# Another order of the same calls on five queues, and another assignment of four PSUM banks

## The chip, the core and the metric

One core of a Trainium2 chip runs the kernel: TensorE (matmuls), VectorE, ScalarE, GpSimd, and SyncE, whose queue issues the DMA. Each engine executes its own list of instructions in order and waits on semaphores that the others raise. The metric is device microseconds of one execution.

## The reference

Sixteen images of 32 x 32 pixels with 128 channels go through two layers in fp32.

```
# layer 0
perceived = depthwise_conv_3x3(x, 3 filters per channel) + b_perc
hid  = gelu(w_up1 @ perceived + b_up1);  h = x + w_up2 @ hid + b_up2
q, k, v = h @ w_qkv + b_qkv
y    = h + softmax over the 3x3 neighbours(q.k * scale) . v
# layer 1
xn   = group_norm(y, 8 groups) * gamma + beta
q, k, v = xn @ Wq + bq, xn @ Wk + bk, xn @ Wv + bv        # 1024 pixels
out  = xn + (softmax(q k^T * scale) v) @ Wp + bp          # 1024 x 1024 scores an image
```

## The kernel before

**Stages.** The images run through a software pipeline. A turn `it` works on four of them: full attention of a = it, local attention, group norm and the first projections of layer 1 of b = it + 1, convolution, `up2` and q, k, v of layer 0 of c = it + 2, and loading and transforming d = it + 3. Each engine's block has three lists of calls written out by hand, `fill_program` (until the pipeline is full), `turn_program(it)` for it = 1 to 12, and `drain_program` (the last three images). In these lists the order of calls is the order of the engine's instructions. `turn_program` is one text for all turns, with a, b, c, d for the images.

**Arithmetic.** fp32 matmuls are three reduced passes of a high and a low part (`mm3`, lines 522 to 524): ScalarE writes the high part (`g_hi`, `h_hi`, `xn_hi`, `qq_hi`, `kk_hi`), GpSimd or VectorE the low one (`g_lo`, `h_lo`, `xn_lo` on GpSimd at line 1423, `qq_lo`, `kk_lo` on VectorE at line 1749). The index behind the image is a half (0, 1), a quarter, a tile of 128 queries (0 to 7), or a unit of the convolution (0 to 5).

**Full attention.** `scores(a, t)` fills a score tile in PSUM, `ps_s` and `ps_t` in turn; `row_max` (VectorE, 1845) reads it; `exp` (ScalarE, 1074) writes 128 x 1024 exponentials `e`, SP's `move_out` (408) writes them to DRAM in blocks, `move_in` (413) reads them back with keys on the partitions, and `et_turn` (VectorE, 1855) transposes 32 x 32 blocks into `et`. `values(a, j)` (TensorE, 689) multiplies two tiles of `et`, `a_part` (ScalarE, 1090) copies the result, `output_projection(a, k)` (658) projects half an image, VectorE's `output` (1863, 1868) scales and adds, SP's `store` (399) writes 256 KB. SP's `load_x` (383) is four DMAs. An `exp(n, t)` waits for more than its scores:

```
                act.wait_ge(*max1_ready.after(n, t))
                act.wait_ge(*written[t % 2].after(n, t // 2 - 1))
                act.wait_ge(*et_ready.after(n, t - 2 if t == TILES - 1 or by_pe(n, t + 1) else t - 3))
```

so exp(a,7) needs et_turn(a,5), and exp(a,5) needs et_turn(a,2).

**The others on the way.** `v(c, k)` (581) is read by `v_half` (VectorE, 1754, `v_tok`), `qq` and `kk` (522 to 524 on `xn`) by `qq_hi_half` and `kk_hi_half` (ScalarE, 1048 and 1054), `conv` by `take` (ScalarE, 971) and VectorE's `end_row` (1734), `up2` by `h_half` (VectorE, 1742), `vv` (648) by `vv_half` (ScalarE, 1061), local attention by `local_mask_max`, `halo_turn`, `y_half`. `gelu` (983) of image c needs the last `end_row`.

**PSUM.** Apart from the two score tiles TensorE writes into four work banks. `FILL_PLAN`, `BANK_PLAN` and `DRAIN_PLAN` list their uses in TensorE's order, as (call, index, [image,] bank), in which `as`, `at`, `av` are local scores, probabilities and values, `gn` group_moments, `pv` values, `pj` output_projection. `bank_free` finds the use before in the same bank and makes TensorE wait until that one has been read:

```
    before = USES[:USES.index((user, x, m, bank))]
    found = [(u, y, k) for u, y, k, b in before if b == bank]
```

Of the kernel before, what the change touches and what calls it, by code (L numbers as in the profile page):

```python
# [32 lines left out]
class Count:  # L33
# [14 lines left out]
    ("as", 0, 2), ("as", 1, 0), ("conv", 0, 1), ("as", 2, 0), ("conv", 1, 1), ("at", 0, 3), ("conv", 2, 0),  # L48
    ("as", 3, 1), ("conv", 3, 2), ("at", 1, 3), ("at", 2, 1), ("conv", 4, 0), ("conv", 5, 3), ("at", 3, 2),
    ("av", 0, 1), ("av", 1, 3), ("pv", 0, 0), ("up2", 0, 2), ("gn", 0, 0), ("pv", 1, 3), ("k", 0, 1), ("v", 0, 0),  # L50
    ("qq", 0, 3), ("pj", 0, 1), ("kk", 0, 2), ("pv", 2, 0), ("up2", 1, 1), ("kk", 1, 0), ("q", 0, 2), ("qq", 1, 3),
    ("v", 1, 1), ("vv", 0, 1), ("k", 1, 0), ("pv", 3, 2), ("q", 1, 0), ("vv", 1, 3), ("pj", 1, 2),
]
FILL_PLAN = [
    ("conv", 0, 0, 1), ("conv", 1, 0, 3), ("conv", 2, 0, 0), ("conv", 3, 0, 1), ("conv", 4, 0, 1), ("conv", 5, 0, 3),
    ("conv", 0, 1, 3), ("conv", 1, 1, 0), ("up2", 0, 0, 1), ("conv", 2, 1, 3), ("v", 0, 0, 1), ("up2", 1, 0, 2),
    ("k", 0, 0, 3), ("q", 0, 0, 1), ("conv", 3, 1, 2), ("k", 1, 0, 0), ("q", 1, 0, 1), ("as", 0, 0, 0),
    ("as", 1, 0, 3), ("as", 2, 0, 2), ("conv", 4, 1, 1), ("as", 3, 0, 3), ("at", 0, 0, 0), ("conv", 5, 1, 2),
    ("at", 1, 0, 0), ("v", 1, 0, 3), ("at", 2, 0, 3), ("av", 0, 0, 1), ("at", 3, 0, 3), ("av", 1, 0, 2),
    ("up2", 0, 1, 1), ("gn", 0, 0, 0), ("up2", 1, 1, 0), ("k", 0, 1, 1), ("q", 0, 1, 3), ("qq", 0, 0, 0),  # L60
    ("kk", 0, 0, 1), ("kk", 1, 0, 2), ("vv", 0, 0, 3), ("q", 1, 1, 0), ("qq", 1, 0, 1), ("k", 1, 1, 0),
    ("v", 0, 1, 2), ("as", 0, 1, 3), ("as", 1, 1, 1), ("as", 2, 1, 0), ("vv", 1, 0, 1), ("conv", 0, 2, 3),
    ("conv", 1, 2, 1), ("at", 0, 1, 2), ("conv", 2, 2, 0), ("conv", 3, 2, 3), ("at", 1, 1, 0), ("as", 3, 1, 1),
    ("at", 2, 1, 2), ("conv", 4, 2, 0), ("v", 1, 1, 3), ("at", 3, 1, 2), ("conv", 5, 2, 1), ("av", 0, 1, 3),
    ("av", 1, 1, 1), ("pv", 0, 0, 0), ("gn", 0, 1, 1), ("up2", 0, 2, 3), ("pv", 1, 0, 1), ("kk", 0, 1, 2),
    ("qq", 0, 1, 3), ("qq", 1, 1, 0), ("pv", 2, 0, 1), ("pj", 0, 0, 3), ("kk", 1, 1, 0), ("up2", 1, 2, 2),
    ("k", 0, 2, 3), ("q", 0, 2, 0), ("v", 0, 2, 2), ("v", 1, 2, 3), ("vv", 0, 1, 1), ("pv", 3, 0, 0), ("k", 1, 2, 2),
    ("q", 1, 2, 3), ("vv", 1, 1, 1), ("pj", 1, 0, 0),
# [3 lines left out]
    ("as", 0, 14, 1), ("as", 1, 14, 3), ("as", 2, 14, 0), ("conv", 0, 15, 2), ("conv", 1, 15, 1), ("as", 3, 14, 2),  # L72
    ("at", 0, 14, 1), ("conv", 2, 15, 3), ("conv", 3, 15, 0), ("at", 1, 14, 3), ("at", 2, 14, 2), ("conv", 4, 15, 0),
    ("av", 0, 14, 1), ("at", 3, 14, 2), ("conv", 5, 15, 3), ("av", 1, 14, 2), ("pv", 0, 13, 3), ("gn", 0, 14, 2),
    ("up2", 0, 15, 1), ("pv", 1, 13, 0), ("qq", 0, 14, 1), ("kk", 0, 14, 2), ("k", 0, 15, 0), ("qq", 1, 14, 3),
    ("q", 0, 15, 1), ("kk", 1, 14, 2), ("v", 0, 15, 0), ("up2", 1, 15, 1), ("pj", 0, 13, 1), ("q", 1, 15, 2),
    ("k", 1, 15, 0), ("as", 0, 15, 1), ("as", 1, 15, 0), ("as", 2, 15, 2), ("pv", 2, 13, 1), ("as", 3, 15, 3),
    ("at", 0, 15, 0), ("pv", 3, 13, 2), ("at", 1, 15, 2), ("pj", 1, 13, 3), ("v", 1, 15, 0), ("at", 2, 15, 1),
    ("vv", 0, 14, 3), ("av", 0, 15, 2), ("at", 3, 15, 1), ("vv", 1, 14, 2), ("av", 1, 15, 1), ("gn", 0, 15, 3),
    ("pv", 0, 14, 1), ("kk", 0, 15, 2), ("qq", 0, 15, 1), ("kk", 1, 15, 3), ("pv", 1, 14, 0), ("pj", 0, 14, 2),  # L80
    ("qq", 1, 15, 1), ("pv", 2, 14, 2), ("pv", 3, 14, 1), ("vv", 0, 15, 1), ("pj", 1, 14, 0), ("vv", 1, 15, 1),
    ("pv", 0, 15, 0), ("pv", 1, 15, 3), ("pj", 0, 15, 2), ("pv", 2, 15, 0), ("pv", 3, 15, 1), ("pj", 1, 15, 1),
# [41 lines left out]
def conv_seq_kernel(nc, ins, out):  # L124
    ctx = ExitStack()
    with ctx:  # L126
# [250 lines left out]
        def _(sp):  # L377
# [38 lines left out]
            def fill_program():  # L416
                load_x(1)
                load_x(2)
                move_out(0, 0)
                move_out(0, 1)  # L420
                move_in(0, 0)
                move_out(0, 2)
                move_in(0, 1)
                move_out(0, 3)
                move_in(0, 2)
                move_out(0, 4)
                move_in(0, 3)
                move_out(0, 5)
                move_in(0, 4)
                move_out(0, 6)  # L430
                move_in(0, 5)
                load_x(3)
                move_out(0, 7)
                move_in(0, 6)
                move_in(0, 7)
                store(0, 0)
                store(0, 1)

            def turn_program(it):
# [6 lines left out]
                move_out(a, 3)  # L446
                move_in(a, 2)
# [6 lines left out]
                load_x(d)  # L454
                move_out(a, 7)
                move_in(a, 6)
                move_in(a, 7)
                store(a, 0)
                store(a, 1)

            def drain_program():
# [16 lines left out]
                move_out(B - 2, 0)  # L478
                store(B - 3, 0)
                move_out(B - 2, 1)  # L480
# [4 lines left out]
                move_in(B - 2, 2)  # L485
                move_out(B - 2, 4)
                move_in(B - 2, 3)
                store(B - 3, 1)
# [18 lines left out]
                move_in(B - 1, 4)  # L507
                move_in(B - 1, 5)
                store(B - 2, 1)
# [8 lines left out]
        def _(te):  # L518
# [197 lines left out]
            def fill_program():  # L716
                fold(0)
                fold(1)
                conv(0, 0)
# [3 lines left out]
                make_weights()  # L723
# [7 lines left out]
                up2(0, 1)  # L731
                k(0, 0)
                q(0, 0)
# [4 lines left out]
                local_scores(0, 1)  # L738
                local_scores(0, 2)
                conv(1, 4)  # L740
                local_scores(0, 3)
                local_probs_t(0, 0)
                conv(1, 5)
                local_probs_t(0, 1)
                v(0, 1)
                local_probs_t(0, 2)
                local_values(0, 0)
                local_probs_t(0, 3)
                local_values(0, 1)
                up2(1, 0)  # L750
                group_moments(0)
                up2(1, 1)
                k(1, 0)
                q(1, 0)
                qq(0, 0)
                kk(0, 0)
                kk(0, 1)
                vv(0, 0)
                q(1, 1)
                qq(0, 1)  # L760
                scores(0, 0)
                k(1, 1)
                scores(0, 1)
                v(1, 0)
                local_scores(1, 0)
                local_scores(1, 1)
                scores(0, 2)
                local_scores(1, 2)
                vv(0, 1)
                scores(0, 3)  # L770
                conv(2, 0)
                conv(2, 1)
                local_probs_t(1, 0)
                conv(2, 2)
                conv(2, 3)
                local_probs_t(1, 1)
                local_scores(1, 3)
                scores(0, 4)
                local_probs_t(1, 2)
                scores(0, 5)  # L780
                conv(2, 4)
                v(1, 1)
# [1436 lines left out]
```

## Time and profile before

| | |
|---|---|
| median of 3 runs | 995.69 us (994.65 to 995.78) |
| profiled execution | span 992.4 us, with some 3.3 us around it against that median |
| TensorE matmuls busy | 949.7 us (96%), 5572 |
| VectorE, ScalarE, GpSimd busy | 790.2 (80%), 614.0 (62%), 358.9 (36%) |
| fill, first turn, twelfth turn's end | 0 to 152.41, 152.41 to 210.82, 852.23 us |
| a turn, from the third on | 58.2 us |
| granted TensorE clock | 0.97 in the fill, 1.00 in turns, 0.98 in the drain |

A share of busy time is an average over the three phases; whether a call can move without loss is read from the stage in which it stands, from what an engine waited for last there.

### The profile page before, as it was taken

Reading aid. Unit: us, or ns where it says so; the run is one execution under the profiler, and the core shown is the slowest. Engines: PE = TensorE matmul, PEld = TensorE weight load, DVE = VectorE, ACT = ScalarE, POOL = GpSimd, SP = SyncE. Lnnn points to the kernel's source line nnn. Section 1 sums busy time; section 2 is a strip of 40 time slices with the busy share of each in tenths; the row PEclk is TensorE's granted clock in tenths of the full one; section 3 lists DMA queues with packets and bytes.
Section 4 is the critical chain, followed back from the end, with each engine's and each line's share of the span. In section 5 each row is a group of like instructions: output and inputs, shape, how many; then the busy total and the mean of one; then the engine's idle time right before and its main releaser. Section 6 shows DMA issues by size and latency. Waiting matters only on the chain. (4 is left out here: it accounts for less than half of the span.)

```text
span 992.4 us, 18592 instructions
## 1 busy us (share of the span) xinstructions
PE 949.7 (96%) x5572; PEld 846.4 (85%) x5572; DVE 790.2 (80%) x1594; ACT 614.0 (62%) x1252; POOL 358.9 (36%) x334
## 2 busy tenths in 40 slices
PE   4978999999999999999999999999999999999977
PEld 4967989888898988989898898989889898988766
DVE  6777977878787887978788787878879787898862
ACT  2576747666575675756667575666757466677432
POOL 4626143351514435152443515244351523431101
PEclk9999999999999999999999999999999999999999
DMA  5101654645466464646646455663746567356663
GB/s 98 23 0 44 192 138 160 183 138 178 113 219 157 140 182 136 185 118 212 169 130 178 135 189 128 201 180 116 190 126 191 137 190 188 119 170 216 189 221 96
DMA packets 170305, 150.71 MB, mean 152 GB/s; under 512 B 71584, under 2 KB 154016, under 8 KB 170272
## 3 DMA queue, kind: packets, MB, share of 16 engines
q1 hardware_dynamic: 169424, 149.90, 53.2%
q10 hardware_dynamic: 848, 0.39, 0.2%
q8 instruction: 18, 0.29, 0.1%
q14 instruction: 15, 0.12, 0.0%
HBM read 75.82 MB, written 74.45 MB: 151 GB/s over the span
## 5 line engine op out<-in xcount | busy, mean ns | idle before, releaser
L689 PE MATMUL work<-et,vv_t 128*128 128x256 f32 x1024 | 233.2, 381 | 0.0
L689 PEld LDWEIGHTS work<-et,vv_t 128*128 128x128 f32 x1024 | 192.1, 190 | 26.2
L1423 POOL TENSOR_TENSOR g_lo<-u,g_hi 128x512 fp32r<-128x512 f32 x60 | 76.4, 1285 | 304.9 <-ACT g_hi L988 304.9
L522 PE MATMUL work<-t_lo,wc_hi 128*128 128x256 f32 x576 | 170.5, 296 | 6.9 <-DVE wc_lo L1671 5.1
L1855 DVE STREAM_TRANSPOSE et<-e_by_keys 128x1024 f32<-128x1024 f32 x126 | 155.7, 1236 | 11.4 <-DMA e_by_keys<-e_blocks 10.4
L524 PE MATMUL work<-t_hi,wc_hi 128*128 128x256 f32 x576 | 163.1, 283 | 0.0
L523 PE MATMUL work<-t_hi,wc_lo 128*128 128x256 f32 x576 | 162.7, 283 | 0.0
L522 PEld LDWEIGHTS work<-t_lo,wc_hi 128*128 128x128 f32 x576 | 110.1, 191 | 8.8 <-issue 7.8
L523 PEld LDWEIGHTS work<-t_hi,wc_lo 128*128 128x128 f32 x576 | 110.2, 191 | 0.7
L524 PEld LDWEIGHTS work<-t_hi,wc_hi 128*128 128x128 f32 x576 | 109.6, 190 | 0.0
L1074 ACT ACTIVATE e<-ps_t,nm 128x1024 f32<-128x1024 f32 x63 | 70.2, 1114 | 47.0 <-DVE et L1855 35.7
L1845 DVE TENSOR_REDUCE nm<-ps_t 128x1 f32<-128x1024 f32 x64 | 77.4, 1209 | 19.3 <-PE ps_t L524 19.2
L1423 POOL TENSOR_TENSOR t_lo<-t_f,t_hi 128x512 fp32r<-128x512 f32 x48 | 67.6, 1430 | 34.1 <-ACT t_hi L962 34.1
L1845 DVE TENSOR_REDUCE nm<-ps_s 128x1 f32<-128x1024 f32 x64 | 77.2, 1207 | 3.1 <-PE ps_s L524 2.9
L1090 ACT ACTIVATE a_all<-work 128x256 f32<-128x256 f32 x64 | 40.0, 629 | 61.6 <-PE work L689 61.6
L1074 ACT ACTIVATE e<-ps_s,nm 128x1024 f32<-128x1024 f32 x63 | 69.8, 1108 | 11.6 <-DVE rec L1863 6.9
L1026 ACT ACTIVATE pn<-p,rec 128x192 f32<-128x192 f32 x128 | 51.2, 447 | 35.6 <-DVE pt L1786 19.6
L1477 POOL TENSOR_TENSOR r_tok<-vv_t,bp_row 128x512 f32<-128x512 f32 x32 | 41.2, 1289 | 70.6 <-DMA out<-r_tok 70.5
L1423 POOL TENSOR_TENSOR h_lo<-h,h_hi 128x512 fp32r<-128x512 f32 x32 | 41.3, 1291 | 67.1 <-ACT h_hi L995 67.1
L1742 DVE SCALAR_TENSOR_TENSOR h<-work,cols,xp 128x512 f32<-128x512 f32 x30 | 22.5, 750 | 47.3 <-PE work L524 47.3
L522 PE MATMUL ps_t<-kk_lo,qq_hi 128*128 128x512 f32 x128 | 56.7, 443 | 1.8 <-ACT e L1074 1.8
L1017 ACT ACTIVATE p<-p,nm 128x204 f32<-128x204 f32 x128 | 57.9, 456 | 0.8 <-DVE nm L1770 0.7
(185 smaller groups left out, 2278.3 us busy)
## 6 DMA issues: line engine op xcount, KB each, us to landing
e_blocks<-e SPq DMA_DIRECT2D x126, 512.0 KB, 3.2
e_by_keys<-e_blocks SPq DMA_DIRECT2D x126, 512.0 KB, 4.5
x_in<-in_x SPq DMA_DIRECT2D x64, 128.0 KB, 5.2
out<-r_tok SPq DMA_DIRECT2D x32, 256.0 KB, 4.0
w_up_t<-in_L_conv_w_up SPq DMA_DIRECT2D x1, 384.0 KB, 4.5
const<-in_const ACTq DMA_DIRECT2D x1, 166.0 KB, 5.3
y<-in_L_conv_w_up ACTq DMA_DIRECT2D x1, 128.0 KB, 5.2
y<-in_L_conv_w_qkv SPq DMA_DIRECT2D x1, 128.0 KB, 4.4
```

The lines of the kernel that those rows point to most:

```text
L522: te.matmul(dst, wh, xl, start=first, stop=False)
L523: te.matmul(dst, wl, xh, start=False, stop=False)
L524: return te.matmul(dst, wh, xh, start=False, stop=last)
L689: mm = te.matmul(bank("pv", j, n)[:, 0:256], vv_t[:, kt, :], et[:, kt, pixels_], start=kt == 0, stop=kt == TILES - 1)
L1017: ins_ = act.activation(tile, tile, ACT.Exp, bias=nm0[:, t:t + 1], scale=-1.0, accum_out=sum0[:, t:t + 1])
L1026: ins_ = act.activation(pn[:, u, :].rearrange("p (r w) -> p r w", r=6), p0[:, 2 * (j % 2) + u, :, 1:1 + W], ACT.Copy, scale=rec0[:, t:t + 1])
L1074: act.activation(e[t % 2][:, :].rearrange("p (a b i) -> p b a i", a=4, b=TILES), score_tile(n, t)[:, :].rearrange("p (b a i) -> p b a i", ...
L1090: act.activation(pixels_, bank("pv", j, n)[:, 0:256].rearrange("p (t q i) -> p t q i", t=2, q=4), ACT.Copy) \
L1423: return pool.tensor_tensor(dst, full, hi, ALU.subtract)
L1477: pool.tensor_tensor(r_tok[:, :, :], vv_t[:, four, :], bp_row[:, :].rearrange("p (a c) -> p a c", a=1) .broadcast_to([128, 4, 128]), ALU.a ...
L1845: dve.tensor_reduce(nm1[:, t:t + 1], score_tile(n, t)[:, :], AX.X, ALU.max, negate=True) \
L1855: dve.transpose(et[:, :, t * 128:(t + 1) * 128].rearrange("p b (q j) -> p q b j", q=4), e_by_keys[t % 2][:, :].rearrange("p (q b j) -> p q ...
```

## The change

Nothing is added and nothing removed: every engine makes the same calls with the same operands. What differs is the order of the calls in the fill, turn and drain lists of all five queues, and the bank of most uses. Of the bank tables these are the lines of the turn on which kk(b,0) and q(c,1) stand:

```diff
-    ("qq", 0, 3), ("pj", 0, 1), ("kk", 0, 2), ("pv", 2, 0), ("up2", 1, 1), ("kk", 1, 0), ("q", 0, 2), ("qq", 1, 3),
-    ("v", 1, 1), ("vv", 0, 1), ("k", 1, 0), ("pv", 3, 2), ("q", 1, 0), ("vv", 1, 3), ("pj", 1, 2),
...
+    ("conv", 5, 0, 2), ("av", 1, 0), ("pv", 0, 1), ("gn", 0, 0), ("up2", 0, 2), ("pv", 1, 3), ("v", 0, 2), ("k", 0, 1),
+    ("qq", 0, 0), ("kk", 0, 2), ("pj", 0, 3), ("pv", 2, 1), ("kk", 1, 2), ("up2", 1, 0), ("q", 0, 3), ("qq", 1, 2),
+    ("v", 1, 1), ("vv", 0, 3), ("pv", 3, 0), ("q", 1, 1), ("vv", 1, 2), ("k", 1, 0), ("pj", 1, 3),
```

TensorE's list of a turn from its second third on:

```diff
+                scores(a, 6)
                 conv(c, 5)
-                local_probs_t(b, 3)
-                local_values(b, 0)
-                scores(a, 6)
                 local_values(b, 1)
+                scores(a, 7)
                 values(a, 0)
-                scores(a, 7)
+                group_moments(b)
                 up2(c, 0)
-                group_moments(b)
                 values(a, 1)
+                v(c, 0)
                 k(c, 0)
-                v(c, 0)
                 qq(b, 0)
+                kk(b, 0)
                 output_projection(a, 0)
-                kk(b, 0)
                 values(a, 2)
+                kk(b, 1)
                 up2(c, 1)
-                kk(b, 1)
                 q(c, 0)
                 qq(b, 1)
+                scores(b, 0)
                 v(c, 1)
-                scores(b, 0)
                 vv(b, 0)
-                k(c, 1)
                 values(a, 3)
                 q(c, 1)
                 vv(b, 1)
+                k(c, 1)
                 output_projection(a, 1)
```

In the fill, TensorE's make_weights moves from behind conv(0,3) to ahead of conv(0,0), q(1,0) ahead of up2(1,1), and on GpSimd h_lo(1,0) ahead of g_lo(1,3). In the drain, vv(15,0) moves from bank 1 to bank 3, and values(15,0) from behind scores(15,7) to between scores(15,5) and scores(15,6).

On ScalarE, in the second half of the first turn, the rows from the first h_hi of image c on read before:

```order
L995 ACTIVATE h_hi<-h 128x512
L988 ACTIVATE g_hi<-u 128x512
L1043 ACTIVATE xn_hi<-y 128x512
L1090 ACTIVATE a_all<-work 128x2x4x32
L988 ACTIVATE g_hi<-u 128x512
L1010 ACTIVATE kp<-work,cols 128x16x32
L1074 ACTIVATE e,sum<-ps_t,nm 128x8x4x32
L1048 ACTIVATE qq_hi<-work,cols 128x512
L1054 ACTIVATE kk_hi<-work,cols 128x512
L1043 ACTIVATE xn_hi<-y 128x512
L1090 ACTIVATE a_all<-work 128x2x4x32
L1054 ACTIVATE kk_hi<-work,cols 128x512
```

and after, from the same h_hi on:

```order
L995 ACTIVATE h_hi<-h 128x512
L1090 ACTIVATE a_all<-work 128x2x4x32
L988 ACTIVATE g_hi<-u 128x512
L1043 ACTIVATE xn_hi<-y 128x512
L1090 ACTIVATE a_all<-work 128x2x4x32
L1010 ACTIVATE kp<-work,cols 128x16x32
L1043 ACTIVATE xn_hi<-y 128x512
L1054 ACTIVATE kk_hi<-work,cols 128x512
L1074 ACTIVATE e,sum<-ps_t,nm 128x8x4x32
L1048 ACTIVATE qq_hi<-work,cols 128x512
L1090 ACTIVATE a_all<-work 128x2x4x32
L1054 ACTIVATE kk_hi<-work,cols 128x512
```

The exp on `ps_t`, which is exp(a,7), stood ahead of qq_hi and the first kk_hi; now the second xn_hi and the first kk_hi stand ahead of it.

On VectorE, at the end of the same turn, before, from h_half(c,1) on (`et` are tiles 6 and 7, `xp` is x_turn, `v_tok` v_half(c,1), `nm` row_max(b,0)):

```order
L1742 SCALAR_TENSOR_TENSOR h<-work,cols,xp 128x512
L1855 STREAM_TRANSPOSE et<-e_by_keys 128x4x8x32
L1749 SCALAR_TENSOR_TENSOR kk_lo<-work,cols,kk_hi 128x512
L1754 TENSOR_TENSOR v_tok<-work,bv_row 128x512
L1855 STREAM_TRANSPOSE et<-e_by_keys 128x4x8x32
L1596 STREAM_TRANSPOSE xp<-x_in 128x16x32 x2
L1749 SCALAR_TENSOR_TENSOR qq_lo<-work,cols,qq_hi 128x512
L1845 TENSOR_REDUCE nm<-ps_s 128x1
L1602 SCALAR_TENSOR_TENSOR d_54<-xp 128x256
```

and after:

```order
L1742 SCALAR_TENSOR_TENSOR h<-work,cols,xp 128x512
L1855 STREAM_TRANSPOSE et<-e_by_keys 128x4x8x32 x2
L1749 SCALAR_TENSOR_TENSOR qq_lo<-work,cols,qq_hi 128x512
L1596 STREAM_TRANSPOSE xp<-x_in 128x16x32 x2
L1845 TENSOR_REDUCE nm<-ps_s 128x1
L1754 TENSOR_TENSOR v_tok<-work,bv_row 128x512
L1612 SCALAR_TENSOR_TENSOR t_f<-d_53 128x8x32 x2
```

v_half(c,1) stood ahead of the last et_turn; now it stands behind it, behind qq_lo, both x_turn and row_max.

On SP's queue, the end of a turn before, from the move_in of tile 5 on:

```order
L413 DMA e_by_keys<-e_blocks 128x1024
L383 DMA x_in<-in_x 32x32x32 x4
L408 DMA e_blocks<-e 128x4x256
L413 DMA e_by_keys<-e_blocks 128x1024 x2
L399 DMA out<-r_tok 128x4x128 x2
```

and after, from the last move_out on:

```order
L408 DMA e_blocks<-e 128x4x256
L413 DMA e_by_keys<-e_blocks 128x1024
L399 DMA out<-r_tok 128x4x128
L413 DMA e_by_keys<-e_blocks 128x1024
L399 DMA out<-r_tok 128x4x128
```

load_x stood ahead of the last move_out; now it is four tiles earlier, behind move_out(a,3) and ahead of move_in(a,2), and the first store stands ahead of the last move_in.

## Rows read from the trace of the kernel before

**Rows 1.** The profile's page: its first line:

```profile
span 992.4 us, 18592 instructions
```

**Rows 2.** Windows: fill, one turn, drain; columns: stretch, length, each engine's busy us:

```profile
0.00:152.41 152.41, 128.64 (x767) 114.32 (x767) 116.40 (x225) 86.67 (x173) 68.42 (x73) 0.97 0.33 80
...
502.83:561.07 58.24, 57.86 (x348) 51.99 (x346) 48.13 (x99) 37.55 (x78) 22.07 (x21) 1.00 0.58 162
...
852.23:992.40 140.17, 126.47 (x681) 108.40 (x679) 98.16 (x197) 76.85 (x157) 26.32 (x22) 0.98 0.58 179
```

**Rows 3.** Timeline of TensorE in the fill: start, length, operation, idle time before:

```profile
80.46 0.79 PE L522 MATMUL work<-g_lo,w_hi 128*128 128x512 f32 x1 [2.37 <-POOL g_lo L1423]
...
83.18 0.45 PE L522 MATMUL work<-h_lo,w_hi 128*128 128x512 f32 x1
```

**Rows 4.** Timeline of TensorE in the drain:

```profile
959.31 0.63 PE L648 MATMUL work<-const,y 128*128 128x128 f32 x4 [3.41 <-ACT a_all L1090]
...
967.46 0.47 PE L522 MATMUL ps_t<-kk_lo,qq_hi 128*128 128x512 f32 x1 [1.82 <-ACT e L1074]
```

**Rows 5.** Timeline of TensorE in turn 7 (a = 7, b = 8, c = 9):

```profile
529.24 0.71 PE L617 MATMUL work<-pt,v_tok 128*128 128x160 f32 x4
...
542.82 0.49 PE L522 MATMUL work<-xn_lo,w_hi 128*128 128x512 f32 x1 [0.38 <-POOL xn_lo L1423]
...
543.62 1.05 PE L658 MATMUL work<-w_vp,a_all 128*128 128x128 f32 x8
...
544.43 0.47 PE L522 MATMUL work<-xn_lo,w_hi 128*128 128x512 f32 x1
...
554.88 0.48 PE L522 MATMUL work<-h_lo,w_hi 128*128 128x512 f32 x1
...
555.66 3.61 PE L689 MATMUL work<-et,vv_t 128*128 128x256 f32 x16
...
558.92 0.59 PE L522 MATMUL work<-h_lo,w_hi 128*128 128x512 f32 x1
```

**Rows 6.** Timeline of ScalarE in turn 7:

```profile
529.48 1.33 ACT L983 ACTIVATE u<-u,cols 128x512 f32<-128x512 f32 x2
...
534.39 1.12 ACT L1074 ACTIVATE e<-ps_s,nm 128x1024 f32<-128x1024 f32 x1
...
543.53 1.11 ACT L1074 ACTIVATE e<-ps_t,nm 128x1024 f32<-128x1024 f32 x1 [0.66 <-DVE et L1855]
...
545.40 0.69 ACT L1054 ACTIVATE kk_hi<-work,cols 128x512 fp32r<-128x512 f32 x1
...
545.99 0.62 ACT L1043 ACTIVATE xn_hi<-y 128x512 fp32r<-128x512 f32 x1
```

**Rows 7.** Timeline of SyncE's queue in turn 7:

```profile
544.76 0.39 SPq L408 DMA_DIRECT2D e_blocks<-e  x1
...
548.54 0.40 SPq L399 DMA_DIRECT2D out<-r_tok  x1
```

**Rows 8.** DMA landings: move_in at 547.9, move_in at 900.3 (drain), move_out at 544.8:

```profile
DMA to landing us min/median/max: 4.8/4.8/4.8
...
DMA to landing us min/median/max: 4.0/4.0/4.0
...
DMA to landing us min/median/max: 3.2/3.2/3.2
```

**Rows 9.** Timeline of VectorE in turn 7:

```profile
543.34 0.65 DVE L1754 TENSOR_TENSOR v_tok<-work,bv_row 128x512 f32<-128x512 f32 x1
...
553.84 1.23 DVE L1855 STREAM_TRANSPOSE et<-e_by_keys 128x1024 f32<-128x1024 f32 x1
...
555.00 1.26 DVE L1596 STREAM_TRANSPOSE xp<-x_in 128x512 f32<-128x512 f32 x2
...
557.16 0.75 DVE L1749 SCALAR_TENSOR_TENSOR qq_lo<-work,cols,qq_hi 128x512 fp32r<-128x512 f32 x1 [0.90 <-ACT qq_hi L1048]
...
557.83 1.21 DVE L1845 TENSOR_REDUCE nm<-ps_s 128x1 f32<-128x1024 f32 x1
```

## What the change does to the time: a prediction

> **What bounds the kernel now.** First the span and the windows by phase [rows 1, 2]. The span is 992.4 us; the median of the runs, 995.69, leaves 3.3 us around it, and every sum below is made on the span with that 3.3 added, which gives 995.7. The fill ends at 152.41, the drain starts at 852.23, and between them lie twelve turns of about 58.24. In the turn shown TensorE is busy for 57.86 of 58.24 us at a granted clock of 1.00, so a turn is TensorE's own work plus 0.38, and no order of the same calls can bring it under 57.86: over twelve turns at most 4.6 us are to be had there. The fill has 152.41 - 128.64 = 23.8 us in which TensorE does nothing, the drain 140.17 - 126.47 = 13.7 (the last 4 behind its last matmul). So the change can gain only at the two ends, while any new wait in a turn counts twelve times.
>
> Next TensorE's own rows, for what ended its idle times: the 0.38 of a turn is qq(b,0) waiting for GpSimd's xn_lo [rows 5]; one of the fill is up2(1,1) waiting 2.37 for g_lo, with slower matmuls behind it [rows 3]; in the drain vv(15,0) waits 3.41 for a_part and scores(15,7) 1.82 for exp [rows 4]. Last the other engines in the same turn, to see how late each would be in the new order [rows 6 to 9].
>
> **The change, part by part: the turn.**
>
> *What goes.* up2(c,0) now stands behind group_moments(b), so the group norm, xn_hi and xn_lo have one up2 more to finish in, some 1.6 us (twice the three matmuls of a half image from 542.82 to 543.62 [rows 5]) against a wait of 0.38: -0.38.
>
> *Chain A, to kk(b,0).* The new bank table gives kk(b,0) bank 2, whose user before it is v(c,0). So kk(b,0) waits for v_half(c,0) on VectorE, and that now stands directly behind et_turn(a,5). What et_turn(a,5) waits for starts at the end of conv(c,5): the last end_row, four gelu, exp(a,6), move_out(a,6), move_in(a,5). From the first gelu to exp(a,6) it took 4.91 (529.48 to 534.39 [rows 6]); from an exp to the issue of its move_out 1.23 (543.53 to 544.76 [rows 6, 7]), and 0.4 for that issue; the landing of a read 4.0 to 4.8 [rows 8]. With end_row and its hand-over (0.8), et_turn (1.2) and v_half (0.65 [rows 9]) the chain is 13.2 to 14.0 long. TensorE's work between the end of conv(c,5) and kk(b,0) is in the new order local_values(b,1), scores(a,7), values(a,0), group_moments(b), up2(c,0), values(a,1), v(c,0), k(c,0) and qq(b,0); now all but the last run without a gap from 529.24 to 542.44 (0.38 ahead of 542.82), and qq takes 0.80: 14.0 [rows 5]. So the chain is as long as its cover. Down to nothing is possible; 0.7 is, where exp(a,5), which needs et_turn(a,2), holds the gelus back. Taken 0.2 for the six hand-overs that the sum leaves out. Everything on TensorE stands behind it.
>
> *Chain B, to values(a,3).* exp(a,7) stood ahead of qq_hi(b,0) and kk_hi(b,0) on ScalarE; now kk_hi(b,0) is ahead of it. So the last block of exponentials can't start before kk(b,0) is done, however early its scores are. From the start of kk(b,0): 0.97 to kk_hi (544.43 to 545.40), 0.59 until ScalarE takes the next (545.40 to 545.99), the same 1.23 from exp to the issue of move_out(a,7), 3.2 to its landing, then move_in(a,7) [rows 5 to 8]. With a landing of 4.8 as in this turn et_turn(a,7) starts at kk + 10.8, with 4.0, the quickest read, at kk + 10.0. The transpose lasts 1.16 (553.84 to 555.00 [rows 9]), so with about 0.2 for the hand-over values(a,3) can start at kk + 12.2 or + 11.4. TensorE gets there at kk + 11.26: before it took 555.66 - 544.43 = 11.23, less k(c,1) (0.78, 554.88 to 555.66), which moves behind values(a,3), plus output_projection(a,0) (0.81, 543.62 to 544.43), which moves behind kk(b,0) [rows 5]. That is a wait of 0.1 to 0.9.
>
> Behind values(a,3) comes q(c,1) in bank 1, whose user before it is v(c,1). v_half(c,1) is now queued on VectorE behind et_turn(a,7), qq_lo(b,1), both x_turn(d) and row_max(b,0): 1.16 + 0.67 + 1.26 + 1.13 + 0.65 = 4.87 after et_turn(a,7) begins [rows 9], so q(c,1) starts at kk + 15.7 or + 14.9. TensorE's pace is 11.26 + 3.26 (555.66 to 558.92) = 14.5. The two waits together are therefore 1.2 with a landing of 4.8 and 0.4 with 4.0; the longer includes the shorter. Before, both had cover: exp(a,7) ended 11.0 us ahead of values(a,3), now it ends some 8.6 ahead (11.26 less 0.97, 0.59 and 1.1), and the way out, in and through the transpose is longer than that.
>
> Which landing? store(a,0) was issued 0.6 us behind this read (547.9 and 548.54 [rows 7]) and the read took 4.8; without a store the read with the same spacing to the one before took 4.0 [rows 8]. Now the store is issued ahead, by some 2.4 us, and overlaps less of the read but its first part. I take 4.6, nearer the row with a store: 1.0. A page bears on this: the Trainium skill (DMA: Bandwidth & Descriptors, section "Two DMAs through the same engine are not ordered") says that within one queue of one engine descriptors start in order, pipelined. By that rule a store 2.4 us ahead has started before the read and one behind it couldn't hold it up; the trace doesn't bear the second half out, since it shows 0.8 us more with the store behind.
>
> A turn then: -0.38 + 0.2 + 1.0 = +0.82, twelve times **+9.8**. The bounds are -0.38 + 0 + 0.4 = 0 and -0.38 + 0.7 + 1.2 = +1.5, so 0 to +18.
>
> *Cost nothing.* load_x(d) moved up to behind move_out(a,3) holds SP for its four issues; behind it move_in(a,2) is issued some 3 us later than now, but et_turn(a,2) stands behind row_max(a,5) on VectorE, about where the read lands. If that cover is gone, end_row, the gelus and chain A are late by as much (the third rival). The rest of the turn's moves pair calls with slack on engines that are at most 83% busy (VectorE, 48.13 of 58.24 [rows 2]).
>
> **The fill.** Until up2(0,0) the new order has the same chain (weights, then wc_lo, then conv); make_weights ahead of conv(0,0) is work to be done anyway, in time that was idle. h_lo(1,0) is now ahead of g_lo(1,3) on GpSimd and q(1,0) ahead of up2(1,1) on TensorE, so the 2.37 goes, and its matmuls needn't be slow: six took 2.72 (80.46 to 83.18 [rows 3]), where six at the turn's pace take 1.6. Together **-3.5**, with 0 and -9 as ends (nothing, or the other small waits too).
>
> **The drain.** vv(15,0) moves from bank 1 to bank 3, no longer behind a_part(14,3), which ScalarE does behind exp(15,4); values(15,0) goes between scores(15,5) and (15,6), over the wait for exp. Up to 3.41 + 1.82 = 5.2 goes [rows 4]. But scores(B-3,7), vv(14,0) and values(13,2) shift too, with transposes and reads behind them, and here fewer calls cover a wait. I keep half: **-2.6** (-7 to +2).
>
> Sum: 995.7 - 3.5 - 2.6 + 9.8 = **999.4**.
>
> **The rivals.**
> 1. *The turn loses its wait and gets none that matters* (faster). Reads land in 4.0, v_half is in time: turn 0, so 995.7 - 3.5 - 2.6 = 989.6. For it: load_x is out of the way of move_in(a,5), the store is ahead. Against it: ScalarE's order alone makes exp(a,7) wait for kk(b,0). It decides where chain B is under 0.7. Chance 0.30 (987 to 993.7). It is also where the page's rule on the store would lead.
> 2. *It cancels* (no change). A 0.2 and B 0.7 give +0.52 a turn, +6.2, against -6.1 at the ends: 995.8. Chance 0.21 (993.7 to 997.7).
> 3. *load_x on SP ahead of move_in(a,2)* (slower still). If the read lands 0.8 late for et_turn(a,2), exp(a,5), the gelus and exp(a,6) are 0.8 late, and kk(b,0) with them: 12 x 0.8 = 9.6 on top, 1009. For it: four issues take several us of SP. Against: VectorE's queue ahead of et_turn(a,2). Chance 0.13.
> 4. The forecast, 997.7 to 1005: 0.36.
>
> 0.2% is 2 us, about what a measurement of this kernel can tell from no change. Faster 0.30, within it 0.21, slower 0.49. The range that leaves out 2 in 10 is 987 to 1008.
>
> **What would show it.** Turns of 59.0 instead of 58.24. TensorE idle before values(a,3) with et_turn named, before q(c,1) with v_half (v_tok), a little before kk(b,0); none before qq(b,0). exp(a,7) on ScalarE directly behind kk_hi(b,0). The fill ending 3 us sooner, no 3.41 in the drain. The forecast is wrong if reads in the turn land in 4.0, if v(c,0) and its reader are so early that kk(b,0) moves forward, or if the ends give back more than 10 us.

## The result: 2.6% slower, and the profile after

The kernel with the change takes 1021.23 us (median of 4 runs, 1020.01 to 1024.94), the one before 995.74 in the same session: a ratio of 1.0257, 95% interval 1.0235 to 1.0279, or 25.5 us. The forecast was 999.4, with a range to 1008.

The first lines of the page of the profiled execution, which is a long one (its span alone is above the median of the runs), and then the windows of fill, one turn and drain with the columns of [rows 2]:

```profile
span 1023.2 us, 18559 instructions
...
PE 962.0 (94%) x5572; PEld 847.5 (83%) x5572; DVE 795.5 (78%) x1594; ACT 619.6 (61%) x1252; POOL 358.2 (35%) x334
```

```profile
0.00:154.47 154.47, 131.86 (x766) 116.31 (x767) 111.66 (x222) 86.62 (x172) 66.62 (x73) 0.96 0.31 79
...
514.09:573.61 59.52, 58.25 (x348) 51.65 (x346) 48.77 (x100) 38.11 (x79) 22.15 (x21) 1.00 0.54 159
872.06:1023.20 151.14, 130.90 (x681) 111.25 (x679) 97.87 (x196) 75.28 (x156) 26.89 (x23) 0.96 0.53 166
```

Against [rows 2], all three phases are longer: the first turn starts 2.1 us later (154.47 against 152.41), the twelve turns take 717.6 us (154.47 to 872.06) instead of 699.8, 17.8 more, and the drain takes 151.1 instead of 140.2, 11.0 more. In fill and drain TensorE is also busy for longer with the same matmuls, 131.9 against 128.6 and 130.9 against 126.5, at a lower granted clock: part of what is lost there is not idle time but slow work.

What TensorE waited for in turns 3 to 12 (line, releaser: us, times, longest):

```profile
PE work L522 <- DVE v_tok L1754: 10.0, 10, 1.2
PE work L689 <- DVE et L1855: 4.1, 10, 0.6
```

The wait for xn_lo [rows 5] is gone, as forecast, and the two waits that the prediction put in its place are there, in each of the ten turns: kk(b,0) for v_half (`v_tok`) and values(a,3) for et_turn. In turn 7 they stand in TensorE's timeline at

```profile
553.90 0.40 PE L524 MATMUL work<-xn_hi,w_hi 128*128 128x512 f32 x1
555.27 0.47 PE L522 MATMUL work<-xn_lo,w_hi 128*128 128x512 f32 x1 [0.98 <-DVE v_tok L1754]
...
567.05 3.72 PE L689 MATMUL work<-et,vv_t 128*128 128x256 f32 x16 [0.29 <-DVE et L1855]
```

with the sizes the other way round: 0.98 for the one sized at 0.2. ScalarE's timeline of the same turn shows the order at work:

```profile
540.42 1.28 ACT L983 ACT_TABLE_LOAD   x1
541.71 0.72 ACT L983 ACTIVATE u<-u,cols 128x512 f32<-128x512 f32 x1
542.55 0.63 ACT L988 ACTIVATE g_hi<-u 128x512 fp32r<-128x512 f32 x1
...
547.11 1.11 ACT L1074 ACTIVATE e<-ps_s,nm 128x1024 f32<-128x1024 f32 x1
...
554.22 0.61 ACT L1043 ACTIVATE xn_hi<-y 128x512 fp32r<-128x512 f32 x1
556.32 0.69 ACT L1054 ACTIVATE kk_hi<-work,cols 128x512 fp32r<-128x512 f32 x1 [1.49 <-PE work L524]
556.91 1.10 ACT L1074 ACTIVATE e<-ps_t,nm 128x1024 f32<-128x1024 f32 x1
```

exp(a,7) (556.91) starts the moment kk_hi(b,0) is off the engine, and ScalarE stands idle for 1.49 us ahead of kk_hi. VectorE shows what exp(a,7) could have started on, and what kk(b,0) waits for:

```profile
553.30 1.25 DVE L1855 STREAM_TRANSPOSE et<-e_by_keys 128x1024 f32<-128x1024 f32 x1 [1.53 <-DMA e_by_keys<-e_blocks]
554.47 0.65 DVE L1754 TENSOR_TENSOR v_tok<-work,bv_row 128x512 f32<-128x512 f32 x1
...
565.75 1.25 DVE L1855 STREAM_TRANSPOSE et<-e_by_keys 128x1024 f32<-128x1024 f32 x1 [0.98 <-DMA e_by_keys<-e_blocks]
```

et_turn(a,5) is done at 554.55, and that is all exp(a,7) still needed. VectorE waited 1.53 us for that transpose's data. v(c,0), which v_half(c,0) reads, is off TensorE at 552.89 (line 581, 551.84 and 1.05 long), so v_half(c,0) could have run in the last 0.4 of that wait and into the next 0.3; it stands behind the transpose. The read for et_turn(a,7) landed in

```profile
DMA to landing us min/median/max: 4.3/4.3/4.3
```

between the 4.0 and 4.8 of [rows 8].

### The profile page after: what moved, and what is told of

Same layout as the page of the kernel before. It is cut to its first block and busy times, and to the rows that moved or that the text cites. A ratio compares the mean times of both kernels' runs of the same rounds, so it can differ in the third digit from the quotient of the medians.

```text
span 1023.2 us, 18559 instructions
## 1 busy us (share of the span) xinstructions
PE 962.0 (94%) x5572; PEld 847.5 (83%) x5572; DVE 795.5 (78%) x1594; ACT 619.6 (61%) x1252; POOL 358.2 (35%) x334
## 5 line engine op out<-in xcount | busy, mean ns | idle before, releaser
L522 PE MATMUL work<-t_lo,wc_hi 128*128 128x256 f32 x576 | 165.1, 287 | 0.0
L1026 ACT ACTIVATE pn<-p,rec 128x192 f32<-128x192 f32 x128 | 51.1, 447 | 38.1 <-PE work L604 17.9
L1423 POOL TENSOR_TENSOR t_lo<-t_f,t_hi 128x512 fp32r<-128x512 f32 x48 | 60.8, 1291 | 23.4 <-ACT t_hi L962 23.4
L1749 DVE SCALAR_TENSOR_TENSOR kk_lo<-work,cols,kk_hi 128x512 fp32r<-128x512 f32 x32 | 23.9, 748 | 55.4 <-ACT kk_hi L1054 55.4
L522 PE MATMUL ps_s<-kk_lo,qq_hi 128*128 128x512 f32 x128 | 55.1, 430 | 2.1 <-ACT e L1074 1.9
```

The lines of the kernel that those rows point to most:

```text
L522: te.matmul(dst, wh, xl, start=first, stop=False)
L1026: ins_ = act.activation(pn[:, u, :].rearrange("p (r w) -> p r w", r=6), p0[:, 2 * (j % 2) + u, :, 1:1 + W], ACT.Copy, scale=rec0[:, t:t + 1])
L1423: return pool.tensor_tensor(dst, full, hi, ALU.subtract)
```

## The experiments

**Which phase loses.** Three kernels take over one phase of the change on all five queues, with its bank table, and leave the other two as before. The edit is that phase's part of the change; a line of TensorE's list for each:

```diff
+                make_weights()
                 conv(0, 0)
```

> Only the fill lists of the five queues and its bank table are those of the change; turn and drain are as before. If the three phases add up, this is the 2.06 us by which the first turn starts later in the trace after the change: +1 to +3. The rival, that the new fill only loses where it hands over to a new turn (its first turn took 61.1 instead of 58.4), gives 0 here; the prediction's own step said -3.5.

```diff
+                kk(b, 0)
                 output_projection(a, 0)
```

> Only the turn lists and the turn's bank table are those of the change. If the phases add up: twelve turns 1.3 to 1.5 longer, +15 to +19. If the old fill hands over as badly to the new turn as the new one does, the first turn is 2.7 longer here too; if not, it is as long as the third. The prediction's two waits alone would be +9.8.

```diff
+                values(B - 1, 0)
                 scores(B - 1, 6)
```

> Only the drain lists and its bank table are those of the change. If the drain's own order costs what the trace shows: +10 to +12. The rival, that the drain is late because the new turn leaves VectorE, ScalarE or SP behind at the seam, gives 0 to +4.

Measured: 1.0025 (1.0013 to 1.0037), 1.0150 (1.0127 to 1.0173) and 1.0062 (1.0037 to 1.0087). With 996 us that is 2.5, 14.9 and 6.2, together 23.6 of 25.5: the three losses are each phase's own and nearly add up. The drain's 6.2 lies between the 10 to 12 and the 0 to 4 that were expected of the two cases; the trace's 11.0 is more than the runs bear out. The seam is a small part: the old fill with the new turn has a first turn of 60.1 us where both new have 61.1.

**SP's queue.** The fourth kernel of that session undoes SP's order in the turn:

```diff
                 move_out(a, 3)
-                load_x(d)
                 move_in(a, 2)
...
                 move_in(a, 5)
+                load_x(d)
                 move_out(a, 7)
                 move_in(a, 6)
-                store(a, 0)
                 move_in(a, 7)
+                store(a, 0)
                 store(a, 1)
```

> The changed kernel with SP's list of the turn as before (load_x ahead of the last move_out, first store behind the last move_in). If load_x or the store is what makes the new turn's waits, up to 1.3 a turn comes back: -10 to -16 against the changed kernel. If they come from the order on ScalarE and VectorE, the same time or a little longer (the last move_in lands 0.3 later for each turn): 0 to +5 against the changed kernel.

It gave 1.0265 (1.0240 to 1.0289), the changed kernel's time, and the same two waits in its turns 3 to 12:

```profile
PE work L522 <- DVE v_tok L1754: 13.4, 10, 1.5
PE work L689 <- DVE et L1855: 3.8, 7, 0.7
```

So neither load_x nor the store makes them; the third rival, and the store's place as a cause, fall.

**The two calls.** Each wait has one call whose place can take it away. Both are moved one at a time, then together, then together with fill and drain of before. exp(a,7) goes back to its place ahead of kk_hi(b,0). v_half(c,0) goes to a new place: behind et_turn(a,5) it stood in the kernel before too (542.18 and 543.34 in VectorE's timeline of turn 7), and it is the new bank of kk(b,0), as the prediction says, that makes TensorE wait for it. Another bank for kk(b,0), the other way to take this wait away, was not tried.

```profile
542.18 1.23 DVE L1855 STREAM_TRANSPOSE et<-e_by_keys 128x1024 f32<-128x1024 f32 x1
543.34 0.65 DVE L1754 TENSOR_TENSOR v_tok<-work,bv_row 128x512 f32<-128x512 f32 x1
```

The edits:

```diff
                 xn_hi_half(b, 1)
+                exp(a, 7)
                 kk_hi_half(b, 0)
-                exp(a, 7)
```

> The changed kernel with one call moved in the turn on ScalarE: exp(a,7) back ahead of kk_hi(b,0). In the trace of the changed kernel exp(a,7) could start at 554.8 instead of 556.9, and kk_hi(b,0) would still be in time. If this order is the cause of the waits at values(a,3) and q(c,1) (0.29 + 0.39 in turn 7), they go: some 0.7 a turn, -8 us against the changed kernel; kk(b,0) still waits 1.0 for v_half(c,0). Rival: the reads or the store set the landing, and values(a,3) waits as before: 0.

```diff
+                v_half(c, 0)
                 et_turn(a, 5)
-                v_half(c, 0)
```

> The changed kernel with one call moved in the turn on VectorE: v_half(c,0) ahead of et_turn(a,5), for which VectorE waits idle 1.5 us. If kk(b,0) waits only because v_half stands behind that transpose, its wait of 1.0 goes and et_turn(a,5) is 0.4 later: -0.6 to -1.0 a turn, -7 to -12 us. If the lateness is in the exponentials before it (they set et_turn(a,5)), exp(a,7) and values(a,3) get later by what kk(b,0) gains, and -3 to 0 is left.

> Both moves on the changed kernel. If the two chains are all that the new turn loses, a turn takes TensorE's own 57.9 to 58.1: 12 x 1.5 = -16 to -19 us against the changed kernel, which leaves it 6 to 9 slower than before (fill and drain). If a third wait is hidden behind them, -8 to -14.

> Fill and drain as before, the turn of the change with both moves. If its turns take 57.9 (TensorE's own work, without the 0.38 for xn_lo), it is 12 x 0.3 = 4 us faster than the kernel before, some 991.5; if the seams cost what they cost with the new turn alone (first turn 60.1), it is within 2 us of it.

Measured against before: exp(a,7) alone 1.0105 (1.0082 to 1.0129), v_half alone 1.0065 (1.0042 to 1.0088), both 1.0001 (0.9989 to 1.0013), both with the old fill and drain 0.9931 (0.9906 to 0.9955). In us against the changed kernel (1.0257) the first three give back 15, 19 and 25: each more than was expected of it. The idle time that the trace names is less than what a wait costs from start to start (below), and each move shortens the other wait as well: the 10.0 us for v_tok and 4.1 for et of the changed kernel are 8.1 and 2.0 here. In the kernel with exp(a,7) moved, the wait of values(a,3) is gone from turns 3 to 12 and the other is left:

```profile
PE work L522 <- DVE v_tok L1754: 8.1, 10, 0.9
```

With v_half moved it is the reverse, and what is left is small:

```profile
PE work L689 <- DVE et L1855: 2.0, 8, 0.4
```

With both, ScalarE does exp(a,7) where kk_hi(b,0) used to be waited for, and kk_hi follows at once (turn 7):

```profile
542.20 1.11 ACT L1074 ACTIVATE e<-ps_t,nm 128x1024 f32<-128x1024 f32 x1
...
543.30 0.68 ACT L1054 ACTIVATE kk_hi<-work,cols 128x512 fp32r<-128x512 f32 x1
```

and in those turns no idle time of TensorE is listed any more. The windows of turns 3 to 12, of one turn and of the drain in the kernel with the old fill and drain:

```profile
270.16:846.48 576.32, 576.32 (x3444) 517.51 (x3442) 487.09 (x982) 381.24 (x772) 221.66 (x201) 1.00 0.56 164
...
385.46:442.89 57.43, 57.43 (x348) 51.80 (x346) 48.76 (x100) 38.13 (x79) 22.22 (x21) 1.00 0.56 164
846.48:987.50 141.02, 126.53 (x681) 108.69 (x679) 96.74 (x196) 76.86 (x156) 26.65 (x23) 0.98 0.55 178
```

The turn shown is one of the short ones. The ten turns take 57.40 to 57.95 us, 57.63 in the mean; five take 57.40 to 57.43. In the other five q(c,1) starts 3.43 to 3.64 behind values(a,3) instead of 3.27, each time 0.15 behind the end of v_half(c,1): a wait that the list doesn't name, because the matmuls of values(a,3) are recorded as running until then.

The turn loss is thereby settled. This last kernel is also the fastest of the study: the new order of the turn, with two calls moved, is better than the old one, by 6.9 us where 4 were expected.

**The drain, first try.** My theory was that the drain is late because scores(14,0), the first of the last two images' sixteen exponentials, comes 7.6 us later. Two kernels cut the new drain at values(14,1) and keep one half of it, one brings scores(14,0) forward within it (with a_part(13,2) behind exp(14,1) on ScalarE), and one takes a wait from the old drain:

> The kernel before with the first part of the changed drain on all five queues, up to values(14,1) on TensorE, and the old rest. Theory: the drain's last 60 us are a chain of sixteen exponentials and their way through DRAM, and what counts is when its first scores, scores(14,0), are made; the new order makes them 7.6 us later after the drain's start. Then this has most of the loss of the whole new drain: +5 to +8. Rival: the loss is in the last part (values(15,0) between scores(15,5) and scores(15,6), a store ahead of the last read): 0 to +2.

> The kernel before with only the last part of the changed drain, from values(14,1) on. Theory of the late first scores: -2 to +2. Rival: +5 to +8. The prediction's step, that the new banks and the place of values(15,0) take 5.2 us of waits away, would give -5 to -2.

```diff
                 output_projection(B - 3, 0)
+                scores(B - 2, 0)
+                scores(B - 2, 1)
                 values(B - 3, 2)
                 k(B - 1, 1)
-                scores(B - 2, 0)
-                scores(B - 2, 1)
```

> Only the drain is that of the change, with scores(14,0) and scores(14,1) moved ahead of values(13,2) and a_part(13,2) behind exp(14,1), so that the exponentials of image 14 begin some 3 to 4 us sooner. If the late first scores are the cause, 2 to 4 us come back against the new drain alone (which was +6.9): +3 to +5. If not: +6 to +8.

```diff
                 exp(B - 1, 3)
+                a_part(B - 2, 3)
                 exp(B - 1, 4)
-                a_part(B - 2, 3)
```

> The kernel before with one call moved in the drain on ScalarE: a_part(14,3) ahead of exp(15,4). It is ready 1 us before exp(15,4) starts, so the wait of 3.41 before vv(15,0) falls to about 0.4. If TensorE's wait is what the drain loses, -3. If the chain of exponentials sets the end, exp(15,5) gains only what output(14,1) no longer holds up et_turn(15,3), about 1 us: -1.5 to 0.

The first half gave 1.0119 (1.0100 to 1.0139), the last half 1.0041 (1.0025 to 1.0057), the scores brought forward 1.0112 (1.0087 to 1.0137), the wait taken away 0.9990 (0.9980 to 1.0000). The first half is where most is lost, but both halves cost more than expected (+5 to +8 and -2 to +2), and they don't add up to the whole (16 against 6); a likely reason, not tested, is that each also breaks the match with the other. The third run was a miss, and the theory falls in that form: it should have given time back and cost 5 us more than the new drain. The trace says why: k(15,1) now comes behind the two scores as well, its reader on ScalarE stands ahead of exp(14,0), and so exp(14,0) started 3.7 us later in the drain than without the edit, not sooner (table below).

The fourth run is the clearest. The wait of 3.41 before vv(15,0) [rows 4] shrank to 0.81, and this is what followed on TensorE:

```profile
956.68 0.63 PE L648 MATMUL work<-const,y 128*128 128x128 f32 x4 [0.81 <-ACT a_all L1090]
...
965.93 0.51 PE L522 MATMUL ps_t<-kk_lo,qq_hi 128*128 128x512 f32 x1 [4.49 <-ACT e L1074]
...
968.37 4.89 PE L689 MATMUL work<-et,vv_t 128*128 128x256 f32 x19
```

scores(15,7) now waits 4.49 for an exponential where it waited 1.82 [rows 4]: the 2.6 us came back as a wait for exp. The slow matmuls moved with the wait. The windows of the eight us from 960.2 on and of the four behind them in this kernel, and then in the kernel before:

```profile
960.20:968.20 8.00, 3.51 (x12) 2.54 (x11) 3.97 (x4) 1.69 (x3) 0.00 (x0) 0.88 0.47 155
968.20:972.20 4.00, 4.00 (x16) 3.35 (x16) 1.65 (x2) 0.29 (x1) 0.00 (x0) 0.82 0.96 274
```

```profile
960.23:968.23 8.00, 6.18 (x25) 4.79 (x24) 5.76 (x8) 2.04 (x4) 0.00 (x0) 0.79 0.34 104
968.23:972.23 4.00, 4.00 (x20) 3.47 (x19) 0.10 (x1) 0.00 (x0) 0.00 (x0) 1.00 1.05 286
```

In the last four us the granted clock is 0.82 against 1.00, with 16 matmuls begun instead of 20, but in the eight ahead of them, behind its wait of 3.41, the kernel before is the slower one (0.79 against 0.88). Over the 36 us from 952.2 on TensorE is busy for 29.2 us here and 29.3 before, at a mean granted clock of 0.95 in both, and its work ends at the same place. So TensorE's wait in the drain was slack: taken away in one place, it came back in another.

**The drain and the fill, second try.**

```diff
-                exp(B - 2, 7)
                 a_part(B - 2, 1)
+                exp(B - 2, 7)
```

> The kernel before with one call moved in the drain on ScalarE: exp(14,7) behind a_part(14,1), as in the last part of the new drain. In the five drains measured so far the end of TensorE's work lies 50.7 to 52.3 us behind the start of exp(14,7), which itself lies between 84.6 and 99.5 us. Theory: the chain of exponentials from there on sets the end. a_part(14,1) ends at 88.1, so exp(14,7) is 3.5 late and the end with it: +3 to +4. Rival, that the end follows TensorE's waits and exp(14,7) only goes along: 0 to +1.

```diff
                 kk_hi_half(B - 2, 0)
+                exp(B - 3, 7)
                 kk_hi_half(B - 2, 1)
                 qq_hi_half(B - 2, 0)
-                exp(B - 3, 7)
...
+                v_half(B - 1, 0)
                 et_turn(B - 3, 5)
                 row_max(B - 3, 7)
-                v_half(B - 1, 0)
```

> Only the drain is that of the change, with the two moves that mended the turn made in the drain too: exp(13,7) behind kk_hi(14,0) instead of behind kk_hi(14,1) and qq_hi(14,0), and v_half(15,0) ahead of et_turn(13,5). exp(13,7) can then start some 2 us sooner and TensorE loses 1.2 less before qq(14,0). Theory of the chain: 1 to 2.5 us come back against the new drain alone (+6.9), so +4 to +6. If the lateness is made behind that (scores(14,4) to scores(14,6)): +6 to +8.

```diff
-                make_weights()
                 conv(0, 0)
...
                 conv(0, 3)
+                make_weights()
...
-                w_vp_part()
...
                 t_hi_part(1, 0)
+                w_vp_part()
```

> Only the fill is that of the change, with make_weights back behind conv(0,3) on TensorE and w_vp_part behind t_hi(1,0) on ScalarE. In the trace of the new fill make_weights starts at 21.7 behind VectorE's far_units, lasts 3.6 and puts conv(0,0) at 25.1 instead of 22.8. If that is what the fill loses, conv(0,0) goes back to below 23 and 1 to 3 us of the +2.9 come back. If the loss is made later (from 115 us on, local_values(1,1) and the last twenty calls): +2 to +3.5.

```diff
                 qq_hi_half(B - 1, 0)
+                exp(B - 2, 7)
                 kk_hi_half(B - 1, 1)
-                exp(B - 2, 7)
...
                 exp(B - 1, 3)
+                a_part(B - 2, 3)
                 exp(B - 1, 4)
-                a_part(B - 2, 3)
```

> Fill and drain as before, the changed turn with both moves (measured alone at -6.9), and in the drain a_part(14,3) ahead of exp(15,4) and exp(14,7) ahead of kk_hi(15,1). The chain theory gives exp(14,7) 0.6 sooner and, by the run with a_part(14,3) alone, nothing more: -7 to -8.5 against the kernel before.

Measured: exp(14,7) late 1.0018 (1.0006 to 1.0029), the two moves in the new drain 1.0071 (1.0057 to 1.0085), make_weights back 1.0013 (1.0002 to 1.0023), the last kernel, which has the old fill and the new turn with both moves, 0.9942 (0.9923 to 0.9961), no better than 0.9931 without the two edits in the drain. Three of the four missed what the theory expected of them: +1.8 us instead of +3 to +4, +7.1 instead of +4 to +6, -5.8 instead of -7 to -8.5.

From the traces, the start of two exponentials and the end of TensorE's work, in us from the drain's first matmul:

| kernel | exp(14,0) | exp(14,7) | end | end less exp(14,7) |
|---|---|---|---|---|
| before | 48.8 | 84.6 | 136.2 | 51.6 |
| a_part(14,3) first | 48.8 | 84.6 | 136.3 | 51.7 |
| exp(14,7) late | 48.8 | 87.8 | 139.6 | 51.8 |
| last half new | 48.8 | 92.0 | 143.0 | 51.0 |
| whole drain new | 57.1 | 94.5 | 145.5 | 51.1 |
| with the two moves | 55.4 | 93.4 | 142.5 | 49.1 |
| first half new | 57.0 | 95.0 | 147.3 | 52.3 |
| new, scores brought forward | 60.7 | 99.5 | 150.3 | 50.7 |
| last kernel above | 48.9 | 83.9 | 138.3 | 54.4 |

In seven of the nine the end lies 50.7 to 52.3 behind exp(14,7), whatever TensorE waited for. One call moved made exp(14,7) 3.2 us later and the end 3.4 later in the trace; over the runs it cost 1.8 us (0.6 to 2.9). The exponentials and their way through DRAM set the end of the drain, then, but not alone. In the last kernel exp(14,7) is 0.7 sooner and the end 2.1 later than before, and 1.2 later than without its two edits in the drain (84.6 and 137.1 there); behind a wait of 5 us its windows have a stretch in which the clock is at its lower level; the same four us of the kernel before are those at 1.00 above:

```profile
962.90:966.90 4.00, 4.00 (x11) 3.15 (x10) 0.68 (x1) 0.00 (x0) 0.00 (x0) 0.50 0.96 275
```

Of the fill: with make_weights first, TensorE's timeline reads (kernel with the new fill alone)

```profile
21.95 0.77 PE L707 MATMUL ps_s<-r_tok 128*128 128x128 f32 x2 [5.07 <-issue]
...
25.36 0.56 PE L522 MATMUL work<-t_lo,wc_hi 128*128 128x256 f32 x1
```

and with make_weights back behind conv(0,3)

```profile
22.43 0.55 PE L522 MATMUL work<-t_lo,wc_hi 128*128 128x256 f32 x1 [5.98 <-DVE wc_lo L1671]
```

conv(0,0) starts 2.9 us sooner, and 1.2 us (1.0013 against 1.0025) of the fill's 2.5 come back; the intervals of the two overlap. The rest is lost later. The windows from 100 to 125 us, in the kernel before and in the changed one:

```profile
100.00:125.00 25.00, 24.93 (x176) 23.25 (x174) 23.23 (x46) 18.39 (x41) 5.11 (x4) 1.00 0.60 187
```

```profile
100.00:125.00 25.00, 22.99 (x152) 20.88 (x151) 21.76 (x43) 16.30 (x35) 5.08 (x4) 1.00 0.41 137
```

TensorE is idle for 2.0 us there where it was idle for 0.1, most of it in two waits for local attention's probabilities on ScalarE (pn 0.7, pt 1.2). No run takes these two away.

## Why the prediction was wrong, step by step

Most of what was missed lies at the two ends: by the runs they cost 2.5 + 6.2 = 8.7 us where a gain of 6.1 stood. The turn cost 14.9 where 9.8 stood, inside the bounds of 0 to 18. With the ends as forecast the time would have been 995.7 - 6.1 + 14.9 = 1004.5, inside the range; the ends put it outside.

**The turn's gain** (-0.38) was right: nothing waits for xn_lo. What it missed is that the new order makes TensorE's own work shorter. The sentence "no order of the same calls can bring it under 57.86" is refuted by the five turns of 57.40 to 57.43; against those, the turn had 0.43 in hand that the prediction didn't have. What in the order saves it was not measured, nor whether the 57.86 hold short waits that the list doesn't name.

**Chain B** was right in mechanism and size. With the read landing in 4.3, et_turn(a,7) started 10.5 us behind kk(b,0) (555.27 to 565.75) where 10.0 to 10.8 stood, and the cost, from start to start against the same calls in the turn of 57.43, is about 0.9, where 1.0 was taken: 0.38 between values(a,3) and q(c,1), where the wait for v_half(c,1) hides, and 0.53 with the 0.29 ahead of values(a,3). Moving exp(a,7) back removed the listed wait. That the landing of 4.3 came out near the 4.6 taken is partly luck: the 4.6 was argued from the store's place between two single reads, and that place shows no effect (last section).

**Chain A** is the term of the turn that was mis-sized: "Taken 0.2", measured 1.14 from start to start. kk(b,0) starts 1.37 behind the matmul before it, and such matmuls follow each other every 0.23; 0.98 of the 1.14 is listed as idle, the rest is the overlap of one matmul with the next. The chain was put at 13.2 to 14.0 us and took 14.7, from the end of conv(c,5) at 540.55 to kk(b,0) at 555.27; its cover, put at 14.0, was 13.6 (14.7 less the 1.14). That v_half(c,0) "now" stands behind et_turn(a,5) is no part of the change, as shown above; the new bank of kk(b,0) is. In the chain two pieces were short: the first gelu began 1.16 behind conv(c,5), not 0.8, because exp(a,5) and the table load in front of it ended only at 541.70 (the prediction had named this case, at 0.7, and not taken it); and from the first gelu to exp(a,6) it took 5.40, not 4.91. Most of that, 0.34, lies where two g_hi now stand right behind the gelu they read (from the first gelu's start to its g_hi's 0.84, from the second's 0.74, where before two gelu back to back took 1.24), the rest around the table load. The prediction had taken the 4.91 from the old order without asking whether the new one changed it. Turn by turn: -0.38 - 0.43 + 1.14 + 0.9 = +1.2, against the 59.52 - 58.24 = 1.28 of turn 7 and the +0.82 forecast. With the first turn's 2.7 the twelve make 17.8 in the trace; the forecast said 9.8, with bounds up to 18.

**The fill** (-3.5 forecast, +2.5 measured): the step that failed is that make_weights "is work to be done anyway, in time that was idle". It waits for work of VectorE's that ends at 21.6, so it begins only where conv(0,0) would have begun, and takes 3.55 us there, at a granted clock of 0.50 behind a pause, where it took 1.84 between convolutions. By the run with make_weights back this is worth 1.2 us. The wait of 2.37 at up2(1,1) did go, and its matmuls ran at full clock. But group_moments(0) in front of it then waited 2.07 instead of 0.60, and up2(1,1) starts at 80.46 in both kernels. scores(0,0) starts at 89.01 as against 89.12, with vv(0,1) and k(1,1) already done: up to there the new fill loses nothing. The 2.1 us by which the first turn is late in the trace are the waits behind that point (3.1 us of idle time instead of 1.1), for which the prediction had no term.

**The drain** (-2.6 forecast, +6.2 measured): the step that failed is "Up to 3.41 + 1.82 = 5.2 goes", of which half was kept. It priced waits of TensorE as if TensorE set the end. The wait of 3.41 did go, but the waits listed for the whole drain came to 16.1 us instead of 9.5. Taking just that wait of 3.41 away is worth 1.0 us (0 to 2), as the run with a_part(14,3) showed. What the new order does to the exponentials (exp(13,5) 7.1 us later, exp(14,7) 9.9 later) could have been looked for in the order before the result, and wasn't. How much of the 6.2 is the chain of exponentials and how much the lower clock that longer pauses bring with them stays open: TensorE's busy time with the new drain alone is 130.3 us against 126.5, 3.8 of the 9.4 us by which that drain is longer in the trace. It spends 6.8 us at the lower level where the kernel before spends 3.4. The new drain with the two moves spends 3.4 us there as well, and its end lies 49.1 behind exp(14,7) instead of 51.1.

**The rivals.** The forecast's sign held and its case (up to 1005) did not. Rival 3, the largest loss that was named (1009), falls with its reason: undoing SP's order changed nothing.

## What to carry to other kernels

In a hand-made order of in-order queues, look in each queue for a call that waits for late data while a call behind it has all it needs: here two of them, exp(a,7) behind a kk_hi that waited 1.49 us and v_half(c,0), ready 0.4 us sooner than the transpose ahead of it, made the difference between 2.6% slower and no slower. When the order changes, durations between two points of a chain must be taken anew from the calls that now stand between them. Where another chain sets the end (exponentials and DRAM in the drain), a wait of TensorE is slack, and taking it away moves it.

## What the runs showed of the hardware

- The same matmuls in another order take another time on TensorE: five of ten turns take 57.40 to 57.43 us in the new order with both calls moved, where the old order has 57.86 of busy time, at a granted clock of 1.00 in both.
- A wait costs TensorE more than the idle time that is listed for it, since its matmuls overlap: kk(b,0) has 0.98 listed and lost 1.14.
- Behind a pause the clock can be lower: behind the 4.49 us before scores(15,7) the granted clock was 0.82 over four us, and behind some 5 us in the last kernel 0.50, the 1.2 GHz level. The Trainium skill (TensorE: Matmul & The Clock Gate, section "What's actually happening") says that the clock gate sets the lower level when TensorE has been idle and the higher when it is busy; these rows agree.
- Whether a store is issued ahead of a read or behind it shows no effect here. In turns 3 to 12 the last read of the turn landed in 4.2 to 4.6 us in the changed kernel, with a store issued 2.1 us ahead of it, and in 3.8 to 4.8 us in the kernel with SP's order undone, with the store 0.6 behind; the means are 4.43 and 4.44. The 0.8 us between the two single reads of [rows 8] is within that spread, so the prediction's reading that a store behind a read holds it up is not borne out.
